# Attention value products of three steps cut into two column halves, with a score slot between

## The diff under test

`weigh` gets a parameter `parts`. With one part it handles 256 of the step's 512 columns; the semaphore at the end is raised by part 1. In `second_half`, which runs for groups 0 to 6, steps 4, 5 and 6 are issued as two parts with a slot, for step 6 also a pair, between them. The first parts of steps 5 and 6 stand further ahead in the order than the whole steps stood.

```diff
-            def weigh(n, step):
+            def weigh(n, step, parts=(0, 1)):
                 half, first, units, blocks, per = STEPS[step]
-                if step in FIRST_STEP:
+                if step in FIRST_STEP and 0 in parts:
...
                 pe.wait_ge(unit_exp, n * UNITS + first + units)
+                if len(parts) == 1:
+                    blocks = [(blocks[0][0], part * HALF // 2, HALF // 2) for part in parts]
                 for kt, col, width in blocks:
-                    q_lo = max(half * HALF, kt * P) - half * HALF
+                    q_lo = max(half * HALF, kt * P) - half * HALF + (col if len(parts) == 1 else 0)
...
-                mm.then_inc(pv_mm, 1)
+                if 1 in parts:
+                    mm.then_inc(pv_mm, 1)
...
                 pair(n, 22)
-                weigh(n, 4)
+                weigh(n, 4, (0,))
                 slots_of(n + 1, 13)
+                weigh(n, 4, (1,))
                 pair(n, 24)
+                weigh(n, 5, (0,))
                 slots_of(n + 1, 14)
-                weigh(n, 5)
+                weigh(n, 5, (1,))
                 pair(n, 26)
-                slots_of(n + 1, 15, 16)
+                slots_of(n + 1, 15)
+                weigh(n, 6, (0,))
+                slots_of(n + 1, 16)
                 pair(n, 28)
-                weigh(n, 6)
+                weigh(n, 6, (1,))
                 ring_event(("rows", n + 1, 0))
```

## The computation

```python
scores = jnp.einsum('bhqd,bhkd->bhqk', q, k) * scale
scores = scores + alibi[None]
scores = jnp.where(causal[None, None], -jnp.inf, scores)
weights = jax.nn.softmax(scores, axis=-1)
out = jnp.einsum('bhqk,bhkd->bhqd', weights, v)
```

## Baseline

| | |
|---|---|
| median of 3 runs | 368.74 us |
| lowest, highest | 364.99, 369.24 us |
| profiled execution: its own time, span | 369.74, 367.8 us |
| mean granted TensorE clock | 0.935 |
| PE busy | 320.9 us (87%) |
| PEld busy (weight loads, overlap PE) | 179.5 us (49%) |
| DVE busy | 259.3 us (71%) |
| ACT busy | 209.7 us (57%) |
| L573, value products | 81.5 us |

### Profiler output for the unedited kernel

The page is one execution under the profiler, slowest core; times in us unless marked ns, Lnnn a source line. Parts: engine busy times, 40 slices in busy tenths (PEclk is TensorE's granted clock), DMA queues, the critical chain, the costliest instruction groups (busy, mean ns, idle before and its releaser), DMA issues.

```text
span 367.8 us, 7149 instructions
## 1 busy us (share of the span) xinstructions
PE 320.9 (87%) x2800; PEld 179.5 (49%) x2800; DVE 259.3 (71%) x392; ACT 209.7 (57%) x389; POOL 32.7 (9%) x53
## 2 busy tenths in 40 slices
PE   2995799787799899899899899899899789989956
PEld 2654355643335435435445444545444345458845
DVE  4798387388968788788688778878877200367775
ACT  3314022080657877777777777777776756462721
POOL 2034016330000000000000000000000000000020
PEclk9996699878579999999999999999999969999998
DMA  7954575732600560380280180090000000000006
GB/s 240 389 140 129 171 238 164 111 113 74 88 2 4 73 73 4 63 85 4 53 94 3 35 113 4 17 125 10 4 0 4 5 0 2 0 2 0 2 0 229
DMA packets 14881, 26.33 MB, mean 72 GB/s; under 512 B 2576, under 2 KB 7824, under 8 KB 14704
## 3 DMA queue, kind: packets, MB, share of 16 engines
q1 hardware_dynamic: 14848, 25.88, 32.1%
HBM read 18.27 MB, written 7.90 MB: 71 GB/s over the span
## 4 chain that ended last, share of the span: by engine, by line
PE 64%; DVE 15%; ACT 8%; issue 4%; DMA 4%; SPq 2%; POOLq 0%; POOL 0%; ACTq 0%; DVEq 0%
PE unit_ps L573 19%; PE unit_ps L540 13%; PE slot_ps L457 11%; PE unit_ps L412 5%; ACT probs L939 4%; DVE neg_max L1241 3%; DVE neg_max L1244 3%; PE slot_ps L626 2%; PE slot_ps L466 2%; PE unit_ps L626 2%; PE unit_ps L551 2%; DVE stats L1154 2%; PE slot_ps L585 1%; DMA k_parts<-early 1%; PE slot_ps L610 1%
## 5 line engine op out<-in xcount | busy, mean ns | idle before, releaser
L939 ACT ACTIVATE probs<-unit_ps 128x512 f32<-128x512 f32 x288 | 157.9, 596 | 68.0 <-PE unit_ps L540 35.2
L1241 DVE TENSOR_REDUCE neg_max<-slot_ps 128x2 f32<-128x1024 f32 (+1 forms) x128 | 143.2, 1153 | 37.6 <-PE slot_ps L457 21.8
L457 PE MATMUL slot_ps<-k_stack,q_stack 56*128 56x512 f32 (+3 forms) x384 | 75.7, 430 | 12.2 <-DMA k_stack<-k_parts 4.6
L540 PE MATMUL unit_ps<-q_stack,k_stack 56*128 56x512 f32 (+3 forms) x384 | 72.9, 417 | 12.8 <-ACT probs L939 9.3
L573 PE MATMUL unit_ps<-probs,v_all 128*32 128x512 f32 (+3 forms) x768 | 81.5, 513 | 0.0
L457 PEld LDWEIGHTS slot_ps<-k_stack,q_stack 56*128 56x128 f32 x384 | 36.0, 198 | 51.5 <-issue 21.5
L540 PEld LDWEIGHTS unit_ps<-q_stack,k_stack 56*128 56x128 f32 x384 | 34.5, 192 | 52.9 <-ACT probs L939 48.4
L1244 DVE TENSOR_REDUCE neg_max<-slot_ps 128x4 f32<-128x512 f32 (+1 forms) x32 | 29.9, 953 | 10.1 <-PE slot_ps L466 10.0
L412 PE MATMUL unit_ps<-h_t,wqkv_sb 128*128 128x512 f32 x48 | 25.3, 668 | 0.0
L466 PE MATMUL slot_ps<-masks_sb 64*128 64x64 bf16 (+1 forms) x384 | 25.2, 211 | 0.0
L573 PEld LDWEIGHTS unit_ps<-probs,v_all 128*32 128x32 f32 x768 | 16.6, 110 | 15.0 <-ACT probs L939 6.6
(11 more groups left out here) (116 smaller groups left out, 292.6 us busy)
## 6 DMA issues: line engine op xcount, KB each, us to landing
q_parts<-early SPq DMA_DIRECT2D x16, 256.0 KB
q_stack<-q_parts SPq DMA_DIRECT2D x14, 256.0 KB
q_stack<-q_parts SPq DMA_DIRECT2D x18, 128.0 KB
x_sb<-in_x SPq DMA_DIRECT2D x4, 512.0 KB, 7.7
out_y<-x_sb SPq DMA_DIRECT2D x8, 256.0 KB, 2.5
k_stack<-k_parts SPq DMA_DIRECT2D x14, 128.0 KB
ropeq_sb<-in_rope_q SPq DMA_DIRECT2D x2, 768.0 KB, 8.9
k_stack<-k_parts SPq DMA_DIRECT2D x18, 64.0 KB
```

What stands on the lines that cost most here:

```text
L457: mm = nc.tensor.matmul(ps[:, at:at + width], q_stack[buf][rows, s, tile * P:(tile + 1) * P], k_stack[buf][rows, lo:hi], start=(i == 0), s ...
L540: last[r] = nc.tensor.matmul(banks[r][:, at:at + width], k_stack[buf][rows, kt * P:(kt + 1) * P], q_stack[buf][rows, s, q_lo:q_lo + width] ...
L939: nc.scalar.activation(probs[:, place(u), :], unit_ps[:, u % 3, :], ACT.Exp).then_inc(unit_exp, 1)
L1241: nc.vector.tensor_reduce(into[:, :, heads[0]], bank[:, :, 0:width], AX.X, ALU.max, negate=True).then_inc(slot_max, 1)
```

## Measured

Run time went up by 2.9%.

| | before | changed |
|---|---|---|
| median | 368.99 us (4 runs) | 377.75 us (4 runs) |
| lowest, highest | 364.99, 369.39 us | 377.31, 382.0 us |
| profiled execution: its own time, span | 369.74, 367.8 us | 377.79, 375.7 us |
| mean granted TensorE clock | 0.935 | 0.927 |
| PE busy | 320.9 us (87%) | 326.2 us (87%) |

The changed kernel takes 1.029 times the time of before, 95% interval 1.019 to 1.039. In a second set of runs the same kernel took 376.09 us (375.1 to 376.27, 4 runs) beside 369.36 us (13 runs), ratio 1.017, interval 1.014 to 1.020. Both lie above the range of 368 to 375 us.

A forecast was written before the change was run, and what follows sets the result against it. TensorE's own sequence was taken to bound the steady groups of 28 us or so; 0.7 us for three cuts, less small waits, gave 0.5 us a group, 3.5 in all: 368.74 + 3.5 = 372.2 us, range 368 to 375.

The forecast's parts named there:

- each cut costs 0.23 us: Steps 4, 5 and 6 of each group: two halves take 0.13 us more, the product behind starting cold 0.1 us.
- small waits take up 0.15 to 0.2 us a group: In each group, small waits absorb 0.15 to 0.2 us of the added TensorE time, leaving 0.5 us a group.
- the sum of 0.7 us a group: Three cuts in each group's second half at 0.23 us each, 4.8 us over seven groups, before small waits.
- VectorE's gain does not reach slot 17: Slot 13 is issued 0.43 us sooner, but slot 14 and pair 26 come later, so slot 17 gains nothing.
- the strongest way to the other side: Earlier, more even slots keep VectorE and ScalarE fed, cuts cost nothing: 7 x 0.4 = 2.8 us gained, 366 us; no chance given.

## Review

### Why the prediction was wrong

The prediction said 372.2 us, 3.5 more than before, in a range of 368 to 375. Measured were 377.75 us, 8.8 more (ratio 1.029, 1.019 to 1.039), and 376.09 us, 6.7 more, in later runs. The direction and the kind of cause were right, the size was not: the cost of a cut was too small, and the clock had no term at all.

**The main cause of the measured outcome.** Putting slots and a pair between the halves makes TensorE go over from value products (weights of 128x32, four heads side by side) to score products (weights of 56x128) and back more often. Each change lengthens the products on both sides, and from step 4 to pair 26, where TensorE works without a wait in both kernels, the same products took 3.59 us instead of 2.90. This 0.69 us is most of what a steady group grew by, 0.82 us, from 28.49 to 29.31. The other 0.13 us comes from the half of step 6 that now stands ahead of slot 16. Over the six steady groups it was 4.80 us, and group 0 added 0.5, so 5.3 us in all. That it is the parting and not the cut is shown by the same halves put back to back in the places of the whole steps: they ran in 1.01 us as the whole step in 1.00, and left the group at 28.51 us and the kernel at 369.57 us beside 369.47. By themselves these 5.3 us would have given 374.3 us, inside the range; a longer time at 1.2 GHz, 3.0 us of it in one stretch, took the time beyond it.

**The step "each cut costs 0.23 us" was too small.** It took 0.13 us for two halves instead of one step, and 0.1 for one product that starts cold behind a half. The first part was nearly right: a half held TensorE 0.57 us, two 1.14 against 0.99 to 1.00. The second counted only the product behind a half. A score product that now has a half behind it is longer as well, since the half's products begin only later: slot 13 went from 0.33 to 0.43 us. Pair 24, which now stands between two halves, pays for both sides and went from 0.24 to 0.43, and slot 14 with its mask, which now starts behind a half, from 0.34 to 0.45. From the start of step 4 to pair 26 that makes 0.69 us for two cuts, or 0.35 a cut. The Trainium skill's TensorEngine Tiling (Array Packing), section Key Properties, says that a change of the tiling mode, other than a change of tile, drains TensorE. By that rule adjacent halves should cost nothing and parted ones should, and the traces agree: 1.01 us for 16 records back to back, 0.57 us for each 8 when parted. No run here separates the shape of the tiles from another difference between the two kinds, that the value products are fp32 and the score products fp32r.

**The step "small waits take up 0.15 to 0.2 us a group" was near in size, but not in place.** It set the sum of 0.7 us a group down to 0.5. With only steps 4 and 5 cut, pair 26 came 0.68 us late, pair 28 waited 0.41 us for its exponential where it had waited 0.36, and the group took 29.16 us, 0.67 more: nothing was absorbed, as what pair 28 waited for came later by the same amount. What was absorbed lay at step 6. Slot 16, its maximum and slot 17 need 1.82 us and had 2.33 before, so 0.51 us was free: with only step 6 cut, slot 16 came 0.63 us late, 0.57 of it the half itself, and the group took 28.61 us, 0.12 more. In the changed kernel slot 16 came 1.33 us late, and less the 0.51 that is the whole 0.82. The prediction had no term for a half that is moved ahead of slot 16. Counted as TensorE's own work, the cut of step 6 added some 0.3 us, an estimate (0.07 on slot 15, 0.10 on slot 16, 0.15 on the halves); with the 0.69 that is 1.0 us, of which 0.82 was paid. So it is the 0.7 that was mis-sized.

**The step "VectorE's gain does not reach slot 17" held, and the strongest way to the other side did not come.** Slot 13 did come earlier against step 4, but VectorE then idled 0.79 us before the maximum of slot 14. Order alone can cost too: with the steps whole, but step 5 ahead of slot 14 and step 6 ahead of slot 16, slot 16 came 1.14 us late, TensorE idled 0.69 us for its maximum, and the group took 29.13 us, with the kernel at 372.53 us beside 369.47.

**The clock was left out of the range.** In the profiled run of the changed kernel the granted clock stayed at 0.50 (1.2 GHz) to about 113.5 us instead of 105.5, and group 0's stretch took 28.29 us instead of 24.76. With 0.5 us of it explained by the halves (25.27 to 25.28 us in two kernels with halves in group 0 and the clock back by 105.5 us), 3.0 us were the clock's. Behind the last group it was the other way round: between 296 and 310 us the mean clock was 0.88 against 0.76 before, and the end of the kernel took 0.96 us less. The same program in later runs took 376.09 us; its profiled run, with the clock back near 104 us, took 375.1 us, 5.4 more than the profiled run before. There the mean clock between 296 and 310 us was 0.63, and the end took 1.14 us more than before. The other three runs, near 376.2 us, have no trace, and their last 1 us no account. With group 0 alone changed single runs went from 364.95 us (mean clock 0.962) to 375.27 us (0.922), and the kernel before itself went from 364.89 us (0.958) to 371.54 us (0.931). A range of 368 to 375 us around a one-sided delay had no room for this. That the same kernel can find the clock low for different lengths is also what the Trainium skill's TensorE: Matmul & The Clock Gate, section What's actually happening, says of a kernel's first matmuls in several runs; this case's runs show the same of later stretches, with 375.1 and 377.79 us for one program.

Whether the halves in group 0 make the longer low stretch likelier stays open. Of the 22 runs of kernels that part steps 4 and 5 in group 0, seven had a mean clock of 0.927 or less (the four first runs of the change, one of four with only steps 4 and 5 cut, two of ten with group 0 alone changed); of the 72 other runs with a clock on record the lowest had 0.931. This speaks for it, but only one of the seven has a trace, and no run shows how the halves would do it.

### What to carry to other kernels

Cutting a product was free here as long as its parts stayed together; what cost was each go-over between the two kinds of product, 0.3 to 0.35 us for one parted step, and it counts on both sides. Before a wait in a steady loop is booked as slack, follow what it waits for: if that is delayed by the same change, the wait stays and the delay is paid in full. A step that is moved ahead of the last slot before a fixed point costs its length less the slack of that slot's own round trip. That slack is the round trip's usual time less its shortest, which here took the trace of a second kernel to see (2.33 us and 1.82 us).

### What the hardware showed that was not expected

- Two value halves of 256 columns back to back took 1.01 us for 16 records; parted by a slot, 0.57 us each and 0.07 to 0.19 us more on the products around them.
- How long TensorE stood at 1.2 GHz differed from run to run of one program, and its time with it by several us: 364.95 to 375.27 us at mean granted clocks of 0.962 to 0.922, of one kernel on one chip.
